# A five-layer fusion model on one core: an unrolled start, a new order of the routing, and part of the expert weights made on GpSimd

## What was changed

- The start is written out without loops. SP loads the patches two tiles at a time into four places, all at once, and takes over the token stores; `posb` and `h0s` move to another buffer. The accumulators go through four banks. Group 0 of `h` is loaded after four tiles, group 1 after seven, group 2 at the end; the text copy is split in two; constants and weights are issued earlier. VectorE takes tiles 5 to 7 after group 0's norm, and makes `w0low` after that.
- The order of the last routing tiles is new on TensorE, VectorE and ScalarE: `norm2` of tiles 12 and 13 leaves the loop, `choose` and `give_slots` run by pairs, the products go to other banks.
- `pad_tab` is made first after the totals and has a signal of its own, `pads_ready`, for which SP waits ahead of the zero rows; for the tables it waits ahead of the slot tiles.
- The low part of the first expert's weights moves from VectorE to GpSimd: two thirds ahead of tile 10's scatters, one ahead of tile 12's.
- In the second attention ScalarE copies `vT` ahead of the second exponential, and TensorE makes `scores_rest` ahead of `select1`.

```diff
         def _(sp):
-            sp.dma_start(wtok_sb, w_tok).then_inc(S("tables_ld"), 16)
...
+            sp.dma_start(wtok_sb, w_tok).then_inc(S("pt_ld0"), 16)
+            for n in range(IMAGES // 4):
+                sp.dma_start(pt_places[n]..., patches[2 * n:2 * n + 2, :, :, :]...).then_inc(S(f"pt_ld{n}"), 16)
...
+            def load_group(g, tiles):
+                for s in range(2):
+                    sp.wait_ge(S(f"tok_st{s}"), 32 * ((tiles + 1 - s) // 2))
                 sp.dma_start(h[:, g * GT:(g + 1) * GT, :], h0_d[...]...).then_inc(S(f"h_ld{g}"), 16)
+            for t in range(IMAGES // 2):
+                sp.wait_ge(S("tok_ready"), t + 1)
+                for r in range(2):
+                    sp.dma_start(h0_img[2 * t + r, 0:PATCHES, :], h0s[64 * r:64 * r + 64, t % 2, :]).then_inc(S(f"tok_st{t % 2}"), 16)
+                if t == 3:
+                    sp.wait_ge(S("h0_st"), 16)
+                    load_group(0, 3)
+                    sp.dma_start(rowv[:, 1:5, :], row_vectors[:, 1:5, :]).then_inc(S("h_ld0"), 16)
+                if t == 6:
+                    sp.wait_ge(S("h0_st"), 48)
+                    load_group(1, 6)
+            load_group(2, IMAGES // 2)
...
-            sp.wait_ge(S("dve_did"), DID["tables_ready"])
+            sp.wait_ge(S("dve_did"), DID["pads_ready"])
             for e in range(EXPERTS):
...
+            sp.wait_ge(S("dve_did"), DID["tables_ready"])
             for j in range(SLOT_TILES):
...
         def _(pool):
+            def low_first(n):
+                pool.wait_ge(S("split"), n + 1)
+                w = slice(2048 * n, 2048 * n + 2048)
+                return nc.gpsimd.tensor_tensor(f32r(wlow[:, EXPW:][:, w]), wraw0[:, w], whigh[:, EXPW:][:, w], ALU.subtract)
             for t in range(TILES):
+                if t == TILES - 8:
+                    pool.wait_ge(S("s0_ps"), 2 * IMAGES)
+                    low_first(0)
+                    low_first(1)
+                if t == TILES - 6:
+                    low_first(2).then_inc(S("wexp_ready"), 1)
                 scatter(t)
...
         def _(act):
+            act.wait_ge(S("pt_ld0"), 32)
+            act.dma_start(h0_img[0:GT, PATCHES:SEQ, :], txt[0:GT, :, :]).then_inc(S("h0_st"), 16)
+            act.dma_start(const[:, :], constants).then_inc(S("w0_ld"), 16)
+            act.dma_start(wqkv_sb, w_qkv0).then_inc(S("w0_ld"), 16)
+            act.wait_ge(S("h0_st"), 16)
+            act.dma_start(h0_img[GT:IMAGES, PATCHES:SEQ, :], txt[GT:IMAGES, :, :]).then_inc(S("h0_st"), 16)
...
+                if b == IMAGES - 1:
+                    first_reciprocal(b)
                 if b >= 3 and b % 2:
                     keep_x2T(b - 3, 1)
-                first_reciprocal(b)
+                if b < IMAGES - 1:
+                    first_reciprocal(b)
...
-                exp1(b, s, 2)
                 if not first:
                     keep_vT(b)
+                exp1(b, s, 2)
...
         def _(dve):
+            def keep_tok(t):
+                dve.wait_ge(S("tok_ps"), t + 1)
+                if t >= 2:
+                    dve.wait_ge(S(f"tok_st{t % 2}"), 32 * (t // 2))
+                nc.vector.tensor_tensor(h0s[:, t % 2, :], psum[:, t % 4, 0:D], posb, ALU.add).then_inc(S("tok_ready"), 1)
+            for t in range(5):
+                keep_tok(t)
...
             norm_group(0)
             for t in range(2):
                 normed(xn[:, t, :], t).then_inc(S("xn_ready"), 1)
+            for t in range(5, IMAGES // 2):
+                keep_tok(t)
+            dve.wait_ge(S("act_did"), W0_HIGH)
+            step(nc.vector.tensor_tensor(f32r(w0low), wqkv_sb, w0high, ALU.subtract))
...
-                if b >= 3 and not even:
+                if b >= 3 and not even and b + 1 < IMAGES:
                     norm2(b - 3)
...
+            norm2(T12)
             dve.wait_ge(S("ao0_ready"), IMAGES - 1)
             divide0(IMAGES - 1)
+            dve.wait_ge(S("rank_ps"), T10 + 2)
             step(place_rank(2, 0))
+            give_slots(T10)
+            bank_done(T14)
+            add_residual2(T14, 2)
             bank_done(T14 + 1)
+            add_residual2(T14 + 1, 3)
             stats2(T14, 2)
             bank_done(T16)
+            add_residual2(T16, 4)
+            norm2(T14)
             bank_done(T16 + 1)
+            add_residual2(T16 + 1, 5)
             stats2(T16, 2)
+            dve.wait_ge(S("gate_ps"), T12 + 2)
+            step(keep_logits(T12, 2, 6, 0))
+            choose(T12)
             norm2(T16)
+            dve.wait_ge(S("rank_ps"), T12 + 2)
             step(place_rank(2, 2, 0))
             give_slots(T12)
+            dve.wait_ge(S("gate_ps"), T14 + 2)
+            step(keep_logits(T14, 2, 0, 0))
+            choose(T14)
+            dve.wait_ge(S("gate_ps"), T16 + 2)
+            step(keep_logits(T16, 2, 3, 0))
+            choose(T16)
+            dve.wait_ge(S("rank_ps"), T14 + 2)
+            step(place_rank(2, 1, 0))
+            give_slots(T14)
+            dve.wait_ge(S("rank_ps"), T16 + 2)
+            step(place_rank(2, 0, 0))
+            give_slots(T16)
             dve.wait_ge(S("pe_did"), TOTALS)
+            step(nc.vector.tensor_tensor(pad_tab[:, :], psum[0:1, 7, 0:EXPERTS], region[0:1, :], ALU.add))
+            dve.sem_inc(S("dve_did"), 1)
...
-            dve.wait_ge(S("s0_ps"), 2 * IMAGES)
-            for n in range(3):
-                dve.wait_ge(S("split"), n + 1)
-                w = slice(2048 * n, 2048 * n + 2048)
-                m = nc.vector.tensor_tensor(f32r(wlow[:, EXPW:][:, w]), wraw0[:, w], whigh[:, EXPW:][:, w], ALU.subtract)
-            m.then_inc(S("wexp_ready"), 1)
...
         def _(pe):
+            for t in range(IMAGES // 2):
+                if t % 2 == 0:
+                    pe.wait_ge(S(f"pt_ld{t // 2}"), 32 if t == 0 else 16)
+                if t >= 4:
+                    pe.wait_ge(S("tok_ready"), t - 3)
...
             pe.wait_ge(S("w0_ld"), 32)
+            pe.wait_ge(S("tok_ready"), IMAGES // 2)
...
+            o0_tile(T14, 2)
+            pe.wait_ge(S("bank_read"), IMAGES - 2)
+            rank_tiles(T10, 2, 0)
+            o0_tile(T14 + 1, 3)
+            x2T_pair(T12, 1)
             pe.wait_ge(S("vs0_kept"), IMAGES)
+            gate_pair(T12, 6, 0)
+            o0_tile(T16, 4)
+            o0_tile(T16 + 1, 5)
             x2T_pair(T14, 1)
+            gate_pair(T14, 0, 0)
             rank_tiles(T12, 2, 2, 0)
+            x2T_pair(T16, 7)
+            gate_pair(T16, 3, 0)
+            rank_tiles(T14, 2, 1, 0)
+            rank_tiles(T16, 2, 0, 0)
...
                 transpose1(b, s, 1, first)
+                scores_rest(b, s)
                 if not first:
                     pe.wait_ge(S("wT_ready"), 6 * b + 3)
                     select1(b - 1, 1 - s)
-                scores_rest(b, s)
```

More of the change, by code:

```diff
@@ L172, in fusion_kernel @@
         wtok_sb = view(big, 0, PK, D)
-        pt = view(work, 0, 2, PK, P)
-        posb = view(work, 1536, D)
-        h0s = view(work, 1792, 2, D)
+        pt_places = (view(work, 0, 2, PK, P), *(view(work, 4912 + 1536 * n, 2, PK, P) for n in range(3)))
+        posb = view(wexp, 6400, D)
+        h0s = view(wexp, 6656, 2, D)
         xTh = view(over("xT_high", "xbuf", 2 * D, 2 * D), 0, 2, KC, P)
@@ L344, in fusion_kernel @@
             "w0low_ready",
+            "pads_ready",
             "tables_ready",
@@ L364, in _ @@
         def _(sp):
-            sp.dma_start(wtok_sb, w_tok).then_inc(S("tables_ld"), 16)
-            sp.dma_start(posb, pos_table).then_inc(S("tables_ld"), 16)
-            sp.dma_start(rowv[:, :, :], row_vectors).then_inc(S("tables_ld"), 16)
-            with sp.Fori(0, IMAGES // 4) as i:
-                for s in range(2):
-                    t = 2 * i + s
-                    sp.wait_ge(S("tok_ps"), t + 1)
-                    sp.dma_start(pt[:, s, :, :], patches[ds(t, 1), :, :, :].rearrange("o p k n -> p (o k) n")).then_inc(S(f"pt_ld{s}"), 16)
@@ L375, in _ @@
-            sp.wait_ge(S("h0_st"), 32)
-            for s in range(2):
-                sp.wait_ge(S(f"tok_st{s}"), 32 * (IMAGES // 4 + 1))
-            for g in range(GROUPS):
-                sp.dma_start(h[:, g * GT:(g + 1) * GT, :], h0_d[g * GT * P:(g + 1) * GT * P, :].rearrange("(t p) d -> p t d", p=P)).then_inc(S(f"h_ld{g}"), 16)
+            sp.dma_start(wtok_sb, w_tok).then_inc(S("pt_ld0"), 16)
+            for n in range(IMAGES // 4):
+                sp.dma_start(pt_places[n].rearrange("p o k n -> p o (k n)"), patches[2 * n:2 * n + 2, :, :, :].rearrange("o p k n -> p o (k n)")).then_inc(S(f"pt_ld{n}"), 16)
+                if n == 0:
+                    sp.dma_start(posb, pos_table).then_inc(S("tables_ld"), 16)
+                    sp.dma_start(rowv[:, 0, :], row_vectors[:, 0, :]).then_inc(S("tables_ld"), 16)
@@ L574, in _ @@
         def _(act):
-            act.wait_ge(S("pt_ld1"), 16)
-            act.dma_start(h0_img[:, PATCHES:SEQ, :], txt).then_inc(S("h0_st"), 16)
```

(33 more changed lines are left out.)

56 lines of the change are left out of this document (8 added, 48 removed).

## The kernel as it stood

| | |
|---|---|
| median of three runs | 1230.02 us |
| the profiled execution, its own time | 1229.3 us |
| its span, first to last instruction | 1227.2 us |
| TensorE busy | 1030.3 us, 84% |
| VectorE busy | 667.8 us, 54% |
| ScalarE busy | 424.2 us, 35% |
| GpSimd busy | 328.2 us, 27% |
| mean granted clock of TensorE | 0.909 |

### Profiler output for the unedited kernel

One profiled execution on the slowest core, in us unless ns is written; L12 is line 12 of the kernel. 1 busy time (PEld: TensorE's weight loads), 2 busy tenths in 40 slices (PEclk: granted clock), 3 DMA queues, 4 the chain that ended last, 5 costly groups with the idle time before them and its releaser, 6 DMA issues.

```text
span 1227.2 us, 22643 instructions
## 1 busy us (share of the span) xinstructions
PE 1030.3 (84%) x7328; PEld 818.8 (67%) x7328; DVE 667.8 (54%) x1579; ACT 424.2 (35%) x884; POOL 328.2 (27%) x238
## 2 busy tenths in 40 slices
PE   5489979887279999999999995897889898685765
PEld 4368867776268888888888884554566565464643
DVE  0366636776734444444444443895656666554555
ACT  0245555663012222221212221454544545353314
POOL 0000000221542632543606002704333433312104
PEclk8799989998589999999999998998887989796977
DMA  6401144321265323144220001531101101020243
GB/s 239 149 38 48 51 141 151 98 95 40 86 169 185 119 64 142 45 145 147 65 95 27 31 22 57 172 110 45 28 26 34 30 26 28 21 78 27 63 164 113
DMA packets 68699, 104.84 MB, mean 85 GB/s; under 512 B 15141, under 2 KB 53637, under 8 KB 66285
## 3 DMA queue, kind: packets, MB, share of 16 engines
q1 hardware_dynamic: 44941, 52.13, 13.9%
q0 software_dynamic: 5904, 34.61, 7.9%
q10 hardware_dynamic: 17776, 17.04, 4.1%
HBM read 74.60 MB, written 30.41 MB: 86 GB/s over the span
## 4 chain that ended last, share of the span: by engine, by line
PE 66%; DVE 15%; issue 6%; ACT 4%; DMA 4%; ACTq 1%; POOL 1%; DVEq 0%; SPq 0%; POOLq 0%
PE psum L1733 19%; PE psum L1748 10%; PE psum L1589 6%; PE psum L1821 4%; PE psum L1741 3%; PE psum L1846 2%; PE psum L1653 2%; DMA work<-in_patches 2%; PE psum L1874 2%; PE psum L1859 2%; PE psum L1556 1%; ACTq L840 1%; PE psum L1884 1%; PE psum L1957 1%; PE psum L1899 1%
## 5 line engine op out<-in xcount | busy, mean ns | idle before, releaser
L1235 DVE TENSOR_TENSOR work<-work,psum 128x512 f32<-128x512 f32 x86 | 59.1, 688 | 218.4 <-ACT work L724 218.4
L1733 PE MATMUL psum<-w_high,xT_high 128*128 x344 | 139.4, 405 | 1.1 <-DVE xT_low L1229 1.1
L1733 PE MATMUL psum<-w_low,xT_high 128*128 x344 | 135.2, 393 | 0.0
L1733 PE MATMUL psum<-w_high,xT_low 128*128 x344 | 134.7, 391 | 0.0
L724 ACT ACTIVATE work<-psum 128x512 f32<-128x512 f32 x86 | 51.6, 600 | 206.8 <-PE psum L1733 206.8
L1748 PE MATMUL psum<-w_high,hidT_high 128*128 x344 | 103.6, 301 | 0.6 <-DVE hidT_low L1242 0.6
L1748 PE MATMUL psum<-w_high,hidT_low 128*128 x344 | 96.0, 279 | 0.0
L1748 PE MATMUL psum<-w_low,hidT_high 128*128 x344 | 96.0, 279 | 0.0
L522 POOL TENSOR_TENSOR w_low<-big,w_high 128x6144 fp32r<-128x6144 f32 x7 | 94.2, 13463 | 0.6
L520 POOL CAST w_high<-big 128x6144 fp32r<-128x6144 f32 x7 | 37.3, 5324 | 187.9 <-PE psum L1748 177.0
L1733 PEld LDWEIGHTS psum<-w_low,xT_high 128*128 128x128 f32 x344 | 64.8, 188 | 14.8
(11 more groups left out here) (293 smaller groups left out, 2288.9 us busy)
## 6 DMA issues: line engine op xcount, KB each, us to landing
big<-in_w_gu POOLq DMA_DIRECT2D x7, 2048.0 KB, 8.9
work<-v_scratch SPq DMA_DIRECT2D x32, 256.0 KB
big<-in_w_down POOLq DMA_DIRECT2D x7, 1024.0 KB, 11.5
work<-slot_in_scratch SPq DMA_DIRECT2D x43, 128.0 KB, 2.1
slot_out_scratch<-work ACTq DMA_DIRECT2D x43, 128.0 KB, 1.7
v_scratch<-work SPq DMA_DIRECT2D x18, 256.0 KB, 2.0
work<-in_rope SPq DMA_DIRECT2D x18, 192.0 KB, 2.4
work<-in_patches SPq DMA_DIRECT2D x8, 384.0 KB, 4.4
```

Of the source, the lines that this page charges most:

```text
L1235: nc.vector.tensor_tensor(hid[:, s, :], sil[:, s, :], psum[:, 2 * s + 1, :], ALU.mult).then_inc(S("hid_ready"), 1)
L1733: m = nc.tensor.matmul(psum[:, 2 * half + a, :], f32r(x_[:, s, k, :]), f32r(w_[:, ds(at + k * 2 * F + a * F + half * 512, 512)]), start=(k ...
```

## Measured

Run time went down by 2.5%.

The changed kernel takes 1202.7 us (median of 4 runs, 1198.38 to 1203.65) where the kernel before takes 1231.7 beside it (1228.55 to 1238.34): a ratio of 0.9751, 95% interval 0.9703 to 0.9799. The forecast was 1195, its range 1178 to 1212. A second comparison gave 1201.3 beside 1235.5: 0.9719 (0.9682 to 0.9755). By the medians the gain is 29.0 us in the first and 34.3 in the second, where 34 was forecast. The profiled execution took 1203.65 us, its span 1201.8, 25.4 under the span of before.

What follows compares the result with a forecast made beforehand. The experts' 398.6 us keep TensorE busy, untouched; waits in start, routing and second attention were to shrink. Start 14 + second attention 21 - routing 1 = 34 off 1229.3 gives 1195, own range 1187 to 1203, with rivals (1) and (2) 1178 to 1212.

Steps and rivals of the forecast that it cites:

- Start: Start of the kernel: first projection matmul near 43 us, 14 us earlier, with ends of 10 and 18.
- rival (4): Start: stores on SP's queue stand behind loads, round trips remain; gain 10 instead of 14, 1199; chance 0.56 including the forecast.
- Routing order: Routing: new order and earlier pad table bring `pads_ready` at 317, 11 us earlier, with ends of 5 and 13.
- Low part on GpSimd: Routing: GpSimd's subtractions hold VectorE's two-SBUF-input instructions; 12 of their 13.5 us fall on the path.
- 329.7: Routing: time in us forecast for `pads_ready` with GpSimd's subtractions, instead of 317; 1.3 later than the 328.43 before.
- Rival (1): Routing: GpSimd's subtractions fall into VectorE's waits or VectorE slips between; 12 us not lost, 1183; chance 0.18.
- Second attention: Second attention: the two moves save 1.4 us per image, times 15: 21 us, between 9 and 26.
- rival (3): Second attention: TensorE's clock falls, 0.65 instead of 0.85, making the kernel slower, 1241; chance 0.03.
- Rival (2): Second attention hardly gains: VectorE's division and `store_rest`'s stores set the chain; 9 instead of 21, 1207; chance 0.20.

Runs made afterwards that it cites:

- e8: e1 with the patch loads of tiles 4 to 7 issued behind the first token stores on SP's queue: 1184.3 us, ratio 0.9580.
- e4: The kernel before with only the new routing order and the earlier pad table, low part still on VectorE: 1225.8 us, ratio 0.9931.
- e1: The changed kernel with the low part of the first expert's weights back on VectorE: 1187.3 us, ratio 0.9619 to the kernel before.
- e7: e1 with four token places, h's first load behind tile 2's stores, and VectorE's slot and gate instructions behind the first two tiles' low parts: 1182.9 us, ratio 0.9567.
- e9: The changed kernel with GpSimd copying each third of the first expert's weights instead of subtracting, low part left out: 1192.6 us, ratio 0.9642.
- e3: The kernel before with only the new start: 1220.6 us, ratio 0.9894.
- e2: The kernel before with only the second attention's two moves: 1207.5 us, ratio 0.9792.

## Review

### Why the prediction came out right, step by step

**Start: 14 forecast, 10.7 measured.** The step that was mis-sized is the landing of tile 0's stores: 24.6 instead of 21, which held `keep_tok(2)` as said. The 3.6 us went on, with 1.1 more in the stores of tile 2, through the load of `h` (28.73 for 24) and the statistics (34.70 for 30). From statistics to matmul were 11.9 us where 13.2 had been summed: `keep_tok(5)` to `(7)` took 3.4 instead of 4, the low weights 3.35, the rest 5.2 instead of 5.8. This trace has the latest matmul of the six kernels with this start (45.04 to 46.63; the changed kernel again: 45.04), and the five with the old start have it at 56.85 to 58.16; in the mean the start is worth 11.9, half way between the sum's 14 and the 10 of rival (4). e8 shows that the queue was only part of the cause that I gave.

**Routing order: 11 forecast, 8.2 to 9.6 measured** (e4 and e1 to the experts), and 11.0 in e7. What is missing in the first two is VectorE's own subtractions, which I had costed at nothing because TensorE waits for SP there: that cover was gone once the zero rows went out 12 us earlier (28.3 us after `divide0(14)` begins in e1, 40.2 before). In e7 they hold nothing up.

**Low part on GpSimd: 12 forecast, 12.8 measured** (59.7 against 46.9 to the experts). The mechanism was the one told: two subtractions hold `divide0(14)`, 8.85 us for a forecast of 9. The third held `norm2(14)` for 4.8, not `choose(12)` for 3: I had not counted the normalisation, which reads one tensor and two columns of scalars, among the instructions that can be held. Against e7, in which VectorE's own subtractions cost nothing, the low part on GpSimd costs 14.2.

By the rule of the Trainium skill quoted in the prediction ("SBUF — State Buffer", "Who interferes with whom") an instruction that starts first blocks the other to its end. The 9.59 us and the 4.25 beside the copies agree in that VectorE waits to the end, and e9 shows its "reads SBUF" to be the right word on GpSimd's side, where I had tested for two inputs. They don't show who started first: by the records `divide0(14)` and the first subtraction begin together (280.50 and 280.51), and the normalisation begins 0.57 us ahead of the third subtraction (301.15 and 301.72), while a scatter runs on GpSimd. That VectorE waits through two GpSimd instructions in a row is more than the rule says. And of the Trainium skill's sentence on at most one SBUF input the prediction left out the condition, outside the 2-port modes; the same section counts `tensor_scalar`, the operation of the normalisation, among those that can enter them. No run here shows in which mode it ran.

Together the routing lost 3.2 us where 1 was forecast; with the 55.5 to 58.8 us of the unchanged routing it is 0.8 to 4.2. (The 329.7 of the prediction does not come out of its own terms: 317 and 12 make 329.) Rival (1) is refuted by 280.50 and 301.15.

**Second attention: 21 forecast, 23.9 measured.** The step over the 13 images is 11.86 us instead of 13.59, 1.73 for a forecast of 1.4. Here a term was missing, the clock, and it went the other way than rival (3). Windows by image, four of before and one of after:

```profile
889.68:904.50 14.82, 13.69 (x94) 9.19 (x94) 8.87 (x22) 6.78 (x17) 4.66 (x6) 0.77 0.10 27
904.50:917.63 13.13, 11.04 (x95) 7.23 (x95) 8.51 (x19) 6.66 (x17) 4.68 (x6) 1.00 0.12 30
917.63:930.72 13.09, 11.95 (x94) 8.20 (x94) 8.88 (x22) 6.90 (x17) 4.70 (x6) 0.87 0.12 30
930.72:945.64 14.92, 13.65 (x95) 9.19 (x95) 8.42 (x19) 6.89 (x17) 4.67 (x6) 0.77 0.10 27
```

```profile
870.10:882.11 12.01, 10.82 (x95) 7.29 (x95) 9.64 (x21) 6.54 (x17) 4.70 (x6) 1.00 0.13 34
```

An image of before takes 13.1 us whether the clock is 1.00 or 0.87 (up to 13.5 in some) and 14.9 at 0.77; after, all 13 are at 1.00. So about 13.13 - 11.86 = 1.27 us per image are the order, close to the 1.4 of the sum, and 13.59 - 13.13 = 0.46 go with the clock. This split is worked out from the rows; no run held the clock fixed. e3 and e4 bear it out: in the old order 22 of their 26 images take 13.1 to 13.3 us, and the two at 0.76 and 0.77 take 14.5 and 14.9. What brings the clock to 1.00 stays open: all nine kernels with both moves have it over the 13 images, but e3 reaches 0.96 without them. Rival (2) is refuted by e2; what spoke for it does happen, as VectorE's two-input L1377 (the L1356 of the earlier trace rows) now takes 1.07 us in the median, beside GpSimd, instead of 0.19. TensorE waits for it once, 5.7 us in the fifteenth image, where it lasts 7.73 us; the last two of the fifteen steps together gain only 1.3 us.

**The sum.** By the single traces: forecast 14 + 21 - 1 = 34; measured 10.7 + 23.9 - 3.2 = 31.4, less 1.3 in the first attention, 1.3 between the experts and the first selection and 3.4 behind the last: 25.4. Against the span forecast the miss is 8.6: 3.3 from the start, 2.2 from the routing and 6.0 from stretches that the change does not touch, less 2.9 from the second attention. The 6.0 lie inside what these stretches vary by themselves. That 2.9 too much from the second attention, in part the clock's, makes up for half of the 5.5 too little from start and routing is luck. The medians, with gains of 29.0 and 34.3, don't tell a miss of this size from none.

### What to carry to other kernels

Before work is moved to an idle GpSimd, lay its time beside VectorE's timeline instruction by instruction: here 13.5 us of GpSimd, meant to relieve VectorE of 6.7 us that were nearly hidden, cost 12.8 us on the path, and the version without it was 14 us faster. Where it must be there, cut it into short instructions. And after a wait is taken off a path, look again at what had been costed at nothing under it: its cover may be gone.

### What the hardware showed that I had not expected

- A GpSimd copy with one input holds VectorE's two-input instruction as a subtraction does: 4.25 us beside 3.73 us of copies (usual 0.75).
- VectorE's TENSOR_SCALAR is held too: 5.23 us for a normalisation of 128x256 (usual 0.40), 0.97 for one of 564 columns beside the pieces (usual 0.45). Reductions (0.19) and readers of PSUM (0.42) are not.
- A held instruction waited through two long GpSimd instructions in a row (9.59 and 4.25 us) but got in after one of the 256-column pieces (1.38 us).
- Over the same 13 images TensorE's granted clock was 0.87 in the kernel before, 0.96 and 0.93 in e3 and e4 with the same order, and 1.00 in the nine kernels with both moves. In the old order an image took 13.1 us at 1.00, 13.1 to 13.7 at 0.87 and 0.88, and 14.5 to 14.9 at 0.76 and 0.77.
- Stores of 64 KB landed 9 us after their issue (e8) although all that stood ahead of them in their own queue had landed 3 us before they were issued, while another queue carried 3.0 MB.
